# A graph attention layer on eight cores: later loads of x, products ahead of statistics, one store on another queue

## The chip, the cores and the metric

The kernel runs on the 8 cores of one Trainium2 chip. Each core runs the same program on its own share of the rows, and the time is the device time of the slowest core, in microseconds (us). Before the change the median of 3 runs is 190.48 us (189.74 to 190.58). Engines are named TensorE (PE, with its weight loads as PEld), VectorE (DVE), ScalarE (ACT), GpSimd (POOL) and SyncE (SP); L907 is line 907 of the kernel before.

## The reference, cut to what matters

The layer normalises x, applies one hyperbolic graph attention layer over a dense 8192 x 8192 adjacency matrix of zeros and ones, and adds the result to x:

```
h = jnp.maximum(_layernorm(x, axis=-1), 0.0)
logx = logmap0(h, c)                      # arccosh(theta) * y / |y|
Wx = logx[:, 1:] @ W_gcn
h_in = logmap0(proj(expmap0([0, Wx], c), c), c)
h = h_in @ W_att
e = h @ a_att[:F_] + (h @ a_att[F_:]).T
att = softmax(where(adj > 0, e, MASK_FILL), axis=1)
emb = proj(elu(att @ h), c)
out = x + expmap0(sigmoid(logmap0(emb, c)), c)
```

x is 8192 x 256 in float32, adj is int32. Each core computes 1024 of the 8192 output rows and needs all of x and its own 1024 columns of the transposed adjacency matrix.

## The kernel before

The 8192 nodes are 64 tiles of 128. Per tile, VectorE turns 1024 adjacency entries into weights (`mask`, L907: entry > 0 times a power of two of the tile's node), ScalarE and VectorE write the tile's features as a high and a low half in 16 bits (`high`, L483, and `low`, L1058), and TensorE multiplies the features with the masks into PSUM in twelve matmuls (`tile_a`, L769 to L771). A tile's matmuls wait for its mask and its `low`.

The x side runs in chunks of 8 tiles. For each chunk VectorE takes statistics (`bn`, L871, and `mean_sums`, L876), ScalarE applies the ReLU (L472) and the squares (L478), VectorE takes a product of each tile with a vector (`product`, L898) and runs a chain of small steps on 8 columns (`chain`, L935 to L988) with ScalarE's logarithms and exponentials between them.

VectorE's program is a loop over the chunks c = 0 to 7; here one turn is called phase c. Phase c runs `chain(c)`; its small steps are spread among other work, which `fillers(c)` hands out one piece at a time: the 8 masks and 8 `low` of chunk c-1, the statistics of chunk c+2, and the products of chunk c+1. So phase 5 does masks and lows of tiles 32 to 39, statistics of chunk 7 and products of chunk 6. An engine executes its instructions in this written order; an instruction that waits holds up all that stand behind it on its engine.

Two streams of loads feed this. GpSimd's queue brings the adjacency matrix in 16 groups of 4 tiles (L400), cast from int32 to bf16 on the way, into a ring of 10 groups: nine loads are issued at the start, the rest as the ring comes free. SyncE's queue brings x in 8 chunks of 1 MB (L346, L356, L357). Before it issues chunks 3 to 7 SyncE waits for an adjacency group to have landed; which one is in the table `X_AFTER` (L46). So the table spaces the x loads among the adjacency loads.

After the last tile the aggregate is scaled, multiplied with the joined weights (L800) and taken through ELU, sigmoid and the hyperbolic maps, row block by row block. The output leaves in five stores on SyncE's queue (L372), each after a wait for its rows (L371, `rows_ready`).

Of the kernel before, what the change touches and what calls it, by code (L numbers as in the profile page):

```python
# [39 lines left out]
CHUNKS = tuple((a, a + 8) for a in range(0, TILES, 8))  # L40
# [2 lines left out]
RING = 40  # L43
GROUP = 4
GROUPS = TILES // GROUP
X_AFTER = {3: 0, 4: 1, 5: 3, 6: 5, 7: 6}  # L46
WEIGHT_TILES = 4
MEANS = 3
WA = ROWS + 4
# [49 lines left out]
def gnn_kernel(nc, x_nodes, x_rows, adj_a, w_gcn, weights, out):  # L99
    with ExitStack() as ctx:  # L100
# [3 lines left out]
        def sem(name):  # L104
            return ctx.enter_context(nc.semaphore(name))
# [34 lines left out]


        exp_rows, elu_rows, _, agg_rows, xt, spare = [xs[:, i * RT:(i + 1) * RT, :] for i in range(XRING // RT)]


# [117 lines left out]
        rows_ready = sem("rows_ready")  # L262
        stored = sem("stored")
# [26 lines left out]
        def x_chunk(c):  # L290
            a, b = CHUNKS[c]
            return x_nodes[a * P * D:b * P * D].rearrange("(p f) -> p f", p=P)
# [6 lines left out]
        out_v = out.rearrange("(k p) d -> p k d", p=P)  # L299
# [6 lines left out]
        def h_chunk(c):  # L306
            a, b = CHUNKS[c]
            return xs[:, a % XRING:(b - 1) % XRING + 1, :]
# [16 lines left out]
        STORES = ((0, 2), (2, 4), (4, 6)) + tuple((k, k + 1) for k in range(6, RT))  # L325
# [4 lines left out]
        def slots_of(i):  # L330
            a, b = BATCHES[i]
            return slice(a % RT, (b - 1) % RT + 1)
# [3 lines left out]
        def lows_done(eng, tiles):  # L336
            after(eng, low_ready, tiles)
# [3 lines left out]
        @block.sync  # L341
        def _(sp):
            def load_x(c):

                lows_done(sp, CHUNKS[c][1] - XRING)
                sp.dma_start(h_chunk(c).rearrange("p t d -> p (t d)"), x_chunk(c)).then_inc(x_loaded[c], 16)  # L346

            for c in range(len(CHUNKS)):

                if c in X_AFTER:  # L350
                    sp.wait_ge(adj_loaded[X_AFTER[c]], 16)
                if c:
                    load_x(c)
                else:
                    width = HALF * D
                    sp.dma_start(h_chunk(0)[:, 0:HALF, :].rearrange("p t d -> p (t d)"), x_chunk(0)[:, 0:width]).then_inc(x_loaded[0], 16)  # L356
                    sp.dma_start(h_chunk(0)[:, HALF:, :].rearrange("p t d -> p (t d)"), x_chunk(0)[:, width:]).then_inc(x_rest_loaded, 16)  # L357
                    sp.dma_start(att_all, weights[:, 0:DH * D + D]).then_inc(att_loaded, 16)
                    sp.dma_start(wgt_all, weights[:, DH * D + D:]).then_inc(weights_loaded, 16)
            sp.wait_ge(adj_loaded[GROUPS - 1], 16)  # L360
            lows_done(sp, 5 * RT)
            sp.dma_start(xt, xrow_v).then_inc(xt_loaded, 16)
            sp.wait_ge(flag_ready, 1)
            is_wide = sp.value_load(wide_flag[0:1, 0:1])

            def store(i):
                sp.wait_ge(rows_ready, BATCHES[i][1])
                sp.dma_start(out_v[:, slots_of(i), :], xt[:, slots_of(i), :]).then_inc(stored, 16)

            for a, b in STORES:  # L370
                sp.wait_ge(rows_ready, b)  # L371
                sp.dma_start(out_v[:, a:b, :], xt[:, a:b, :]).then_inc(stored, 16)  # L372
            with sp.If(is_wide != 0):
                sp.wait_ge(stored, 16 * len(STORES))
                sp.sem_inc(fast_done, 1)
                for c, (a, b) in enumerate(CHUNKS):
                    sp.dma_start(h32[:, a:b, :].rearrange("p t d -> p (t d)"), x_chunk(c)).then_inc(x_again, 16)
                sp.wait_ge(w_cleared, 1)
                sp.dma_start(w_again[1:P, 0, 0:D - 1], w_gcn[0:P - 1, :]).then_inc(w_loaded, 16)
                sp.dma_start(w_again[:, 1, 0:D - 1], w_gcn[P - 1:D - 1, :]).then_inc(w_loaded, 16)  # L380
                sp.dma_start(xt, xrow_v).then_inc(xt_again, 16)
                for i in range(len(FAST), len(BATCHES)):
                    store(i)
                sp.wait_ge(stored, 16 * (len(STORES) + RT // BRT))
            sp.wait_ge(stored, 16 * len(STORES))
# [77 lines left out]
        def _(act):  # L463
# [166 lines left out]
            def cosh_roots(i):  # L630
                ks = slots_of(i)
                act.wait_ge(sig_norm_log, i + 1)
                for row, scale in ((10, 0.5), (13, -0.5)):
                    act.activation(e8[:, row, ks], e8[:, 9, ks], ACT.Exp, scale=scale).then_inc(sig_norm_ready, 1)

            def cosh_exps(i):
                ks = slots_of(i)
                act.wait_ge(sig_norm_ready, 2 * i + 1)
                for row, scale in ((14, 1.0), (15, -1.0)):
                    act.activation(e8[:, row, ks], e8[:, 10, ks], ACT.Exp, scale=scale).then_inc(cosh_ready, 1)  # L640
# [43 lines left out]
            cosh_log(1)  # L684
            cosh_roots(1)
            cosh_exps(1)

            def work_rows(i):
                elu_stage(i)
                ln_rows(i)  # L690
                theta_rows(i)
                sig_exps(*BATCHES[i])
                sig_logs(*BATCHES[i])
                sigs(*BATCHES[i])
                cosh_log(i)
                cosh_roots(i)
                cosh_exps(i)
# [158 lines left out]
        def _(dve):  # L856
# [45 lines left out]
            def mask(t):  # L902

                if t % GROUP == 0:
                    dve.wait_ge(adj_loaded[t // GROUP], 16)
                edges = mask_tile(t)[:, 0:ROWS]
                dve.tensor_scalar(edges, edges, 0.0, beta[:, t:t + 1], ALU.is_gt, ALU.mult).then_inc(mask_ready, 1)  # L907
# [3 lines left out]
            def variance(c):  # L911

                cs = slice(*CHUNKS[c])
                step.go(dve.tensor_tensor(var[:, cs], st[:, cs, 1], st[:, cs, 4], ALU.subtract))
                step.go(dve.scalar_tensor_tensor(out=gr[:, cs], in0=st[:, cs, 2], scalar=D * LN_EPS, in1=st[:, cs, 5],
                                                 op0=ALU.add, op1=ALU.add))
                yield
                step.settle()
                step.go(dve.tensor_tensor(var[:, cs], var[:, cs], var[:, cs], ALU.mult))
                yield  # L920
                step.settle()
                dve.scalar_tensor_tensor(out=var[:, cs], in0=gr[:, cs], scalar=4.0 / D, in1=var[:, cs],
                                         op0=ALU.mult, op1=ALU.add).then_inc(var_ready, 1)
# [91 lines left out]
            def gram_factor():  # L1015

                dve.wait_ge(w_summed, 1)
                step(dve.tensor_scalar(sc[:, 1:2], scale_ps, -1.0 / (D - 1), -NORM_FLOOR2, ALU.mult, ALU.min))
                dve.reciprocal(sc[:, 1:2], sc[:, 1:2]).then_inc(gram_scale, 1)
                dve.memset(steps[:, 0, :], -1.0).then_inc(bound_step, 1)  # L1020
# [35 lines left out]
            def low(t):  # L1056
                dve.wait_ge(high_ready, t + 1)
                dve.scalar_tensor_tensor(out=g[:, t, 1, :], in0=h_tile(t), scalar=gr[:, t:t + 1], in1=g[:, t, 0, :],  # L1058
                                         op0=ALU.mult, op1=ALU.subtract).then_inc(low_ready, 1)

            def fillers(c):

                if c:
                    for t in range(*CHUNKS[c - 1]):
                        mask(t)
                        yield
                        low(t)
                        yield
                else:
                    gram_factor()  # L1070
                    dve.wait_ge(w_squares, 1)
                    var_1 = variance(1)
                    for t in range(*CHUNKS[0]):
                        product(t)
                        next(var_1, None)
                        yield
                if c == 1:
                    for t in range(*CHUNKS[1]):
                        product(t)
                        yield  # L1080
                if c + 2 < len(CHUNKS):
                    for t in range(*CHUNKS[c + 2]):
                        bn(t)
                        yield
                    mean_sums(c + 2)
                if 0 < c < len(CHUNKS) - 1:
                    for t in range(*CHUNKS[c + 1]):
                        product(t)
                        yield

# [326 lines left out]
```

## Time and profile before

| | before |
|---|---|
| median of 3 runs | 190.48 us |
| profiled execution, its own time | 190.32 us |
| span of the profiled core (the slowest, core 4) | 189.1 us |
| spans of the 8 cores | 187.2 to 189.1 us |
| busy PE / DVE / ACT / POOL | 135.5 / 139.2 / 114.9 / 31.3 us |
| adjacency loads, 16 of 1024 KB | median 45.1 us from issue to landing |
| x loads, 7 of 1024 KB | median 10.1 us from issue to landing |

The span is the time from the first to the last instruction on the profiled core; the run's own time is 1.2 us longer. Busy shares are averages over stages with different limits, so the stages are read one by one: a row of the timeline gives an instruction's start, its length, its engine and line, and in brackets how long its engine stood idle before it and what ended that. A row of a DMA line gives when it was issued and how long it took from the issue to its landing. The granted clock of TensorE is 1.00 at 2.4 GHz and 0.50 at 1.2 GHz.

### The profile page before, as it was taken

Reading aid. Unit: us, or ns where it says so; the run is one execution under the profiler, and the core shown is the slowest. Engines: PE = TensorE matmul, PEld = TensorE weight load, DVE = VectorE, ACT = ScalarE, POOL = GpSimd, SP = SyncE. Lnnn points to the kernel's source line nnn. Section 1 sums busy time; section 2 is a strip of 40 time slices with the busy share of each in tenths; the row PEclk is TensorE's granted clock in tenths of the full one; section 3 lists DMA queues with packets and bytes.
Section 4 is the critical chain, followed back from the end, with each engine's and each line's share of the span. In section 5 each row is a group of like instructions: output and inputs, shape, how many; then the busy total and the mean of one; then the engine's idle time right before and its main releaser. Section 6 shows DMA issues by size and latency. Waiting matters only on the chain.

```text
span 189.1 us, 4137 instructions; the slowest of 8 cores (187.2 to 189.1 us)
## 1 busy us (share of the span) xinstructions
PE 135.5 (72%) x867; PEld 91.0 (48%) x867; DVE 139.2 (74%) x629; ACT 114.9 (61%) x430; POOL 31.3 (17%) x92
## 2 busy tenths in 40 slices
PE   0039009986999999979579999999999979800000
PEld 0038005654666667646346666666666648600000
DVE  0587994999999899719999999698720127994690
ACT  3198789389889589509959979616000024778810
POOL 1490043005017007000700401101000000000000
PEclk9999955999999999999957999999999999875555
DMA  5999999999999999999999999999350000000033
GB/s 119 356 288 185 169 214 237 195 250 166 167 267 178 134 199 245 210 237 167 181 165 162 172 173 137 163 168 170 55 201 3 0 2 2 3 3 0 2 113 116
DMA packets 12206, 28.24 MB, mean 149 GB/s; under 512 B 528, under 2 KB 2576, under 8 KB 11280
## 3 DMA queue, kind: packets, MB, share of 16 engines
q0 software_dynamic: 8448, 16.78, 58.7%
q1 hardware_dynamic: 3728, 11.14, 18.2%
q14 instruction: 21, 0.17, 0.4%
q8 instruction: 9, 0.15, 0.3%
HBM read 43.65 MB, written 1.05 MB: 236 GB/s over the span
## 4 chain that ended last, share of the span: by engine, by line
PE 35%; DVE 19%; DMA 15%; issue 14%; ACT 8%; another core or an unknown queue 3%; DVEq 1%; POOL 1%; ACTq 0%; POOLq 0%
PE psum L769 16%; DMA ring<-adj_a 12%; PE psum L771 8%; PE psum L770 8%; PE psum L800 3%; DVE ring L907 3%; DVE g L1058 3%; DMA xs<-x_nodes 3%; ACT g L483 2%; DVE st L871 2%; DVE junk_v L898 2%; ACT junk_a L478 1%; DVE xs L1257 1%; ACT junk_a L591 1%
## 5 line engine op out<-in xcount | busy, mean ns | idle before, releaser
L769 PE MATMUL psum<-ring,g 128*128 128x512 bf16 x256 | 100.0, 391 | 15.5 <-DVE g L1058 15.2
L771 PE MATMUL psum<-ring,g 128*128 128x259 bf16 x256 | 71.8, 281 | 0.0
L770 PE MATMUL psum<-ring,g 128*128 128x256 bf16 x256 | 71.5, 279 | 0.0
L771 PEld LDWEIGHTS psum<-ring,g 128*128 128x128 f16 x256 | 25.6, 100 | 32.4 <-issue 3.6
L907 DVE TENSOR_SCALAR ring<-ring,s 128x1024 bf16<-128x1024 bf16 x64 | 30.4, 475 | 10.0 <-DMA ring<-adj_a 10.0
L769 PEld LDWEIGHTS psum<-ring,g 128*128 128x128 f16 x256 | 25.7, 100 | 20.2 <-issue 16.7
L472 ACT ACTIVATE xs<-xs,s 128x256 f32<-128x256 f32 x64 | 31.5, 494 | 6.0 <-DVE s L883 5.9
L1058 DVE SCALAR_TENSOR_TENSOR g<-xs,s,g 128x256 f16<-128x256 f32 x64 | 30.2, 472 | 0.1
L483 ACT ACTIVATE g<-xs,s 128x256 f16<-128x256 f32 x64 | 28.1, 495 | 2.9 <-DVE s L986 2.8
L871 DVE BATCH_NORM_STATS2 st<-xs 128x6 f32<-128x256 f32 x64 | 23.5, 412 | 5.7 <-DMA xs<-x_nodes 5.7
L770 PEld LDWEIGHTS psum<-ring,g 128*128 128x128 f16 x256 | 25.4, 99 | 3.9
L478 ACT ACTIVATE junk_a<-xs 128x255 bf16<-128x255 f32 x64 | 25.6, 401 | 0.0
L898 DVE SCALAR_TENSOR_TENSOR junk_v<-xs,v 128x255 bf16<-128x255 f32 x64 | 23.8, 419 | 0.5 <-DVE sc L1053 0.3
L578 ACT ACTIVATE xs<-psum,sc 128x512 f32<-128x512 f32 (+1 forms) x4 | 2.0, 582 | 22.9 <-PE psum L771 22.9
L429 POOL CAST ring<-s 128x8 bf16<-128x8 f32 x8 | 2.0, 250 | 81.2 <-DVE s L988 81.2
L400 POOL DMA_DIRECT2D ring<-adj_a x16 | 12.5, 785 | 6.1 <-DMA xs<-x_nodes 5.6
L472 ACT ACTIVATION_READ_ACCUMULATOR xs<-xs,s 128x1 f32 x64 | 12.0, 187 | 0.0
L478 ACT ACTIVATION_READ_ACCUMULATOR junk_a<-xs 128x1 f32 x64 | 11.9, 187 | 0.0
L727 PE MATMUL psum<-ring 128*128 128x256 f32 x4 | 2.0, 666 | 12.3 <-DVE ring L1006 12.3
L502 ACT ACTIVATE s<-s 128x8 f32<-128x8 f32 x8 | 1.7, 209 | 14.2 <-DVE s L947 14.2
L1128 DVE TENSOR_REDUCE sc<-psum 3x1 f32<-3x128 f32 x1 | 0.3, 279 | 10.9 <-PE psum L777 10.9
L800 PE MATMUL psum<-wj,xs 128*128 128x257 f32 x32 | 7.8, 407 | 0.0
(145 smaller groups left out, 142.3 us busy)
## 6 DMA issues: line engine op xcount, KB each, us to landing
ring<-adj_a POOLq DMA_DIRECT2D x16, 1024.0 KB, 45.1
xs<-x_nodes SPq DMA_DIRECT2D x7, 1024.0 KB, 10.1
xs<-x_nodes SPq DMA_DIRECT2D x2, 512.0 KB, 6.1
xs<-x_rows SPq DMA_DIRECT2D x1, 1024.0 KB, 5.4
out_rows<-xs SPq DMA_DIRECT2D x3, 256.0 KB, 2.5
ring<-weights SPq DMA_DIRECT2D x1, 384.0 KB, 6.9
ring<-weights SPq DMA_DIRECT2D x1, 256.0 KB, 7.3
out_rows<-xs SPq DMA_DIRECT2D x2, 128.0 KB, 3.2
```

The lines of the kernel that those rows point to most:

```text
L400: pool.dma_start(ring[:, slots, 0:ROWS], adj_group(q)).then_inc(adj_loaded[q], 16)
L472: act.activation(h_tile(t), h_tile(t), ACT.Relu, bias=nsum[:, t:t + 1], scale=2.0, accum_out=hs[:, t:t + 1]).then_inc(h_ready, 1)
L478: act.activation(junk_a[:, t % 2, 1:D], h_tile(t)[:, 1:D], ACT.Square, accum_out=ny2[:, t:t + 1]).then_inc(h_squared, 1)
L483: act.activation(g[:, t, 0, :], h_tile(t), ACT.Copy, scale=gr[:, t:t + 1]).then_inc(high_ready, 1)
L769: pe.matmul(acc_a[h][0], lhs, mask[:, ROWS_B:ROWS_B + BANK], **flags)
L770: pe.matmul(acc_b[h], lhs, mask[:, 0:ROWS_B], **flags)
L771: i = pe.matmul(acc_a[h][1], lhs, mask[:, ROWS_B + BANK:ROWS + MEANS], **flags)
L800: i = pe.matmul(zp[k % ZBUFS], agg[:, h, rows], wj[:, h, :], start=(h == 0), stop=(h == DH - 1))
L871: stats.go(dve.bn_stats(st[:, t, :], h_tile(t)))
L898: dve.scalar_tensor_tensor(out=junk_v[:, t % 2, 1:D], in0=h_tile(t)[:, 1:D], scalar=1.0, in1=v[:, 1:D], op0=ALU.mult, op1=ALU.mult, accum_ ...
L907: dve.tensor_scalar(edges, edges, 0.0, beta[:, t:t + 1], ALU.is_gt, ALU.mult).then_inc(mask_ready, 1)
L1058: dve.scalar_tensor_tensor(out=g[:, t, 1, :], in0=h_tile(t), scalar=gr[:, t:t + 1], in1=g[:, t, 0, :], op0=ALU.mult, op1=ALU.subtract).the ...
```

## The change

Three edits, and no instruction more or less in the part up to the last tile.

```
-X_AFTER = {3: 0, 4: 1, 5: 3, 6: 5, 7: 6}
+X_AFTER = {3: 1, 4: 3, 5: 5, 6: 7, 7: 9}
...
-            for a, b in STORES:
+            for a, b in STORES[:-1]:
...
+            a, b = STORES[-1]
+            act.wait_ge(rows_ready, b)
+            act.dma_start(out_v[:, a:b, :], xt[:, a:b, :]).then_inc(stored, 16)
...
-                if c == 1:
-                    for t in range(*CHUNKS[1]):
+                if 0 < c < len(CHUNKS) - 1:
+                    for t in range(*CHUNKS[c if c == 1 else c + 1]):
                         product(t)
                         yield
...
-                if 0 < c < len(CHUNKS) - 1:
-                    for t in range(*CHUNKS[c + 1]):
+                if c == 1:
+                    for t in range(*CHUNKS[2]):
                         product(t)
                         yield
```

The first edit lets x chunks 3 to 7 wait for adjacency groups 1, 3, 5, 7 and 9 instead of 0, 1, 3, 5 and 6. The second takes the last of the five stores from SyncE's queue and puts it on ScalarE's, behind ScalarE's last computation. The third changes the order within VectorE's phases 2 to 6: the products of the next chunk come ahead of the statistics of the chunk after it. Phase 1 has products of chunk 1, statistics of chunk 3, products of chunk 2 before and now; phases 0 and 7 are as they were.

On VectorE, the end of phase 5 and the start of phase 6 before (L871 are the statistics of chunk 7, L898 the products of chunk 6, L972 to L988 the last steps of the chain, L907 the first mask of phase 6):

```order
L976 TENSOR_SCALAR s<-s 128x8
L871 BN_STATS st<-xs 128x6
L979 TENSOR_SCALAR s<-s 128x8
L871 BN_STATS st<-xs 128x6
L983 TENSOR_TENSOR s<-s 128x8
L871 BN_STATS st<-xs 128x6
L986 TENSOR_TENSOR s<-s 128x8
L988 RECIPROCAL s<-s 128x8
L871 BN_STATS st<-xs 128x6 x5
L876 SCALAR_TENSOR_TENSOR s<-st 128x8
L898 SCALAR_TENSOR_TENSOR junk_v,s<-xs,v 128x255 x8
L907 TENSOR_SCALAR ring<-ring,s 128x1024
```

The same place now; the lines are three numbers further down (L874 for L871, L901 for L898, L910 for L907):

```order
L979 TENSOR_SCALAR s<-s 128x8
L901 SCALAR_TENSOR_TENSOR junk_v,s<-xs,v 128x255
L982 TENSOR_SCALAR s<-s 128x8
L901 SCALAR_TENSOR_TENSOR junk_v,s<-xs,v 128x255
L986 TENSOR_TENSOR s<-s 128x8
L901 SCALAR_TENSOR_TENSOR junk_v,s<-xs,v 128x255
L989 TENSOR_TENSOR s<-s 128x8
L991 RECIPROCAL s<-s 128x8
L901 SCALAR_TENSOR_TENSOR junk_v,s<-xs,v 128x255 x5
L874 BN_STATS st<-xs 128x6 x8
L879 SCALAR_TENSOR_TENSOR s<-st 128x8
L910 TENSOR_SCALAR ring<-ring,s 128x1024
```

The products have moved in among the chain's last steps, and the eight statistics with their sum stand as one block right before the next phase's first mask.

On SyncE's queue, the x loads with their waits and the stores now (L346 are x chunks 1 to 7, the first two of them without a wait):

```order
L346 DMA xs<-x_nodes 128x2048 x2
L346 DMA xs<-x_nodes 128x2048 [waits adj_loaded1]
L346 DMA xs<-x_nodes 128x2048 [waits adj_loaded3]
L346 DMA xs<-x_nodes 128x2048 [waits adj_loaded5]
L346 DMA xs<-x_nodes 128x2048 [waits adj_loaded7,low_ready]
L346 DMA xs<-x_nodes 128x2048 [waits adj_loaded9,low_ready]
L362 DMA xs<-x_rows 128x8x256 [waits adj_loaded15,low_ready]
L364 TENSOR_LOAD wide_flag [waits flag_ready]
L372 DMA out_rows<-xs 128x2x256 [waits rows_ready] x3
L372 DMA out_rows<-xs 128x256 [waits rows_ready]
```

Of the two stores of one row block each that stood here at the end, one is left; the other is on ScalarE, behind its last exponential.

## Rows read from the trace of the kernel before

**Rows 1.** The head of the profile page.

```profile
span 189.1 us, 4137 instructions; the slowest of 8 cores (187.2 to 189.1 us)
```

**Rows 2.** PE's timeline: start us, length us, operation, idle before and its end.

```profile
47.34 0.38 PE L769 MATMUL psum<-ring,g 128*128 128x512 bf16 x1 [1.51 <-DVE g L1058]
...
95.53 0.59 PE L769 MATMUL psum<-ring,g 128*128 128x512 bf16 x1 [3.11 <-DVE g L1058]
...
112.37 0.38 PE L769 MATMUL psum<-ring,g 128*128 128x512 bf16 x1
...
154.62 0.27 PE L771 MATMUL psum<-ring,g 128*128 128x259 bf16 x1
```

**Rows 3.** PE in two windows: window, busy us, granted clock, DMA share, GB/s.

```profile
95.00:96.00 1.00, 0.47 (x2) 0.50 1.14 172
...
102.00:103.00 1.00, 1.00 (x9) 1.00 1.11 158
```

**Rows 4.** DVE's timeline: masks that waited for an adjacency group.

```profile
31.95 0.48 DVE L907 TENSOR_SCALAR ring<-ring,s 128x1024 bf16<-128x1024 bf16 x1 [2.43 <-DMA ring<-adj_a]
...
65.01 0.49 DVE L907 TENSOR_SCALAR ring<-ring,s 128x1024 bf16<-128x1024 bf16 x1 [0.69 <-DMA ring<-adj_a]
...
84.18 0.49 DVE L907 TENSOR_SCALAR ring<-ring,s 128x1024 bf16<-128x1024 bf16 x1 [4.93 <-DMA ring<-adj_a]
```

**Rows 5.** Line L346, x chunk 3, chunks 4 and 5, chunks 6 and 7.

```profile
L346 SPq DMA_DIRECT2D xs<-x_nodes x1: 328/328/328, 23.0 to 23.0; - x1
DMA to landing us min/median/max: 9.8/9.8/9.8
...
L346 SPq DMA_DIRECT2D xs<-x_nodes x2: 328/328/328, 31.9 to 48.2; - x2
DMA to landing us min/median/max: 10.1/10.1/10.1
...
L346 SPq DMA_DIRECT2D xs<-x_nodes x2: 328/328/328, 65.0 to 74.9; - x2
DMA to landing us min/median/max: 9.8/10.3/10.9
```

**Rows 6.** Line L400, adjacency group 9: issue at 31.2 us and time to landing.

```profile
L400 POOL DMA_DIRECT2D ring<-adj_a x1: 822/822/822, 31.2 to 31.2; - x1
DMA to landing us min/median/max: 65.6/65.6/65.6
```

**Rows 7.** DVE's timeline: the first statistics, mask or product of a stretch.

```profile
40.11 0.73 DVE L871 BATCH_NORM_STATS2 st<-xs 128x6 f32<-128x256 f32 x2
...
60.63 0.48 DVE L907 TENSOR_SCALAR ring<-ring,s 128x1024 bf16<-128x1024 bf16 x1
...
68.86 0.42 DVE L871 BATCH_NORM_STATS2 st<-xs 128x6 f32<-128x256 f32 x1
...
75.08 0.48 DVE L907 TENSOR_SCALAR ring<-ring,s 128x1024 bf16<-128x1024 bf16 x1
...
87.87 0.42 DVE L871 BATCH_NORM_STATS2 st<-xs 128x6 f32<-128x256 f32 x1
...
94.50 0.48 DVE L907 TENSOR_SCALAR ring<-ring,s 128x1024 bf16<-128x1024 bf16 x1
...
101.95 0.42 DVE L871 BATCH_NORM_STATS2 st<-xs 128x6 f32<-128x256 f32 x1
...
105.25 0.42 DVE L898 SCALAR_TENSOR_TENSOR junk_v<-xs,v 128x255 bf16<-128x255 f32 x1
...
108.03 0.47 DVE L907 TENSOR_SCALAR ring<-ring,s 128x1024 bf16<-128x1024 bf16 x1
```

**Rows 8.** ACT's timeline in phase 5: the chain's first logarithm, with the idle time ahead.

```profile
97.50 0.21 ACT L502 ACTIVATE s<-s 128x8 f32<-128x8 f32 x1 [2.17 <-DVE s L947]
```

**Rows 9.** The last piece of the chain of waits; the last store's issue, line L372.

```profile
183.71 0.48 DVE xs L1257
...
L372 SPq DMA_DIRECT2D out_rows<-xs x1: 1377/1377/1377, 184.4 to 184.4; - x1
```

## The prediction

> **What bounds the kernel now.** I read the page's head first: a span of 189.1 us [rows 1] in an execution of 190.32 us, so 1.2 us lie around it; the median of the runs is 0.16 us higher. Then I read TensorE's timeline, looking for idle time ahead of a tile's first matmul. Tile 8 starts at 47.34 after 1.51 us of idleness, tile 32 at 95.53 after 3.11, each released by VectorE's `low` [rows 2]. From tile 32 on nothing stops TensorE: tile 40 starts at 112.37 and the last matmul ends at 154.62 + 0.27 = 154.89. Tiles 40 to 63 thus take 42.5 us, 1.77 each. Tiles 32 to 39 took 112.37 - 95.53 = 16.8 instead of 8 x 1.77 = 14.2; the windows say why: behind the long idle stretch the granted clock is 0.50, and 1.00 again at 102 [rows 3]. So the end of TensorE's work is set by the last tile that it had to wait for, plus 2.7 us of slow clock.
>
> Next, what held VectorE. Three masks stood waiting for an adjacency group: 2.43 us for group 1, 0.69 for group 5, 4.93 for group 7 [rows 4]. That is 8.05 us, and all of it lies ahead of tile 32.
>
> Last, the two load streams. SyncE issues an x chunk as soon as its adjacency group has landed, so the issue times date the groups: group 0 at 23.0, group 1 at 31.9, group 3 at 48.2, group 5 at 65.0 [rows 5]; group 7 is masked at 84.18, so it landed at about 84.1; group 9 lands at 31.2 + 65.6 = 96.8 [rows 6]. Chunk 7, issued at 74.9, needs some 10 us, so almost nothing but adjacency loads runs after 84.1: groups 8 and 9 take (96.8 - 84.1) / 2 = 6.35 us each. From 23.0 to 96.8 nine groups and five x chunks landed: 73.8 - 9 x 6.35 = 16.6, so one x chunk pushes the adjacency stream back by 3.3 us. An x chunk takes 9.8 to 10.9 us to land; I use 10.1.
>
> **The order of the loads.** By group 1, 3, 5, 7 and 9 one, one, one, two and one x chunks fewer have gone ahead than before. The groups then land at 31.9 - 3.3 = 28.6, 48.2 - 3.3 = 44.9, 65.0 - 3.3 = 61.7, 84.1 - 6.6 = 77.5 and 96.8 - 3.3 = 93.5. The x chunks behind them land 10.1 later: chunk 3 at 38.7, chunk 4 at 55.0, chunk 5 at 71.8, chunk 6 at 87.6, chunk 7 at 103.6. Before, chunk 7 was there at about 84.7. No byte is saved; waits for adjacency are exchanged for waits for x.
>
> The Trainium skill (DMA: Bandwidth & Descriptors, "Queues, rings and completion order") says that each DMA engine takes turns between the queues that have work, a packet at a time. By that rule the later x chunks still slow the adjacency stream as much as they did, and the trace agrees: 10 us for a chunk beside adjacency loads that were issued long before it [rows 5]. Were the queues served in order of issue, chunk 7 would land behind four more groups, at 93.5 + 4 x 6.35 = 118.9, and the time would be over 200 us; no row looks like that.
>
> **The order on VectorE.** Products (8 in 108.03 - 105.25 = 2.8 us) and statistics with their sum (105.25 - 101.95 = 3.3 us, a few chain steps included) [rows 7] change places in phases 2 to 6, so the edit costs no VectorE time by itself. It lets the statistics ask for x 2.8 us later. Behind a waiting statistic stand the next phase's masks and lows, and behind these TensorE. ScalarE's ReLUs of that chunk begin later, at the phase's end, and three of them stand ahead of the next chain's first logarithm on ScalarE; ScalarE stood idle for 2.17 us ahead of that logarithm [rows 8], which hides it. Without that cover it would cost up to the 2.8 us of the products. GpSimd's variance waits for the same statistics, and its next adjacency loads are issued some 3 us later; a load is issued far ahead of its turn (group 9 by 65.6 us [rows 6]), so this costs nothing either.
>
> Phase by phase:
> - Phase 1: the wait of 2.43 goes. Statistics of chunk 3, at 40.11 before, are reached at 37.7, but chunk 3 lands at 38.7. Shift: -1.4. Tile 8 starts at 45.9 (TensorE was free at 45.83).
> - Phase 2: chunk 4 (55.0) is there when it is asked for, about 3.3 ahead of the next phase. Phase 3 starts at 60.63 - 1.4 = 59.2; tile 16 at about 60.3.
> - Phase 3: group 5 is there, 0.69 saved. Statistics at 68.86 - 0.69 - 1.4 + 2.8 = 69.6; chunk 5 lands at 71.8, a wait of 2.2. Phase 4 starts at 71.8 + 3.3 = 75.1, where it was before (75.08).
> - Phase 4: its second group was asked for at 84.18 - 4.93 = 79.25; group 7 lands at 77.5, so 4.93 go. Statistics at 87.87 - 4.93 + 2.8 = 85.7; chunk 6 lands at 87.6, a wait of 1.9. Phase 5 starts at 90.9 instead of 94.50.
> - Phase 5: group 9 (93.5) is asked for at 95.1. Statistics at 101.95 - 3.6 + 2.8 = 101.2; chunk 7 lands at 103.6, a wait of 2.4. Phase 6 starts at 106.9 instead of 108.03.
>
> So 8.05 us of waits for adjacency become 7.5 us of waits for x (1.0, 2.2, 1.9, 2.4), and VectorE is only 1.1 us ahead at phase 6. TensorE gains more. A tile can start 95.53 - 94.50 = 1.03 after its phase. Tile 24 starts at 76.1 (TensorE free at 60.3 + 14.2 = 74.5, 1.6 idle), tile 32 at 91.9 (free at 90.3, 1.6 idle), tile 40 at 107.9 (free at 106.1, 1.8 idle). The single gap of 3.11 is spread over three shorter ones. The gap of 1.51 left the clock up (a matmul of 0.38 us behind it), that of 3.11 did not (0.59) [rows 2, 3]; 1.8 is nearer to 1.51, so I keep the clock at 1.00. Tile 40 then starts 112.37 - 107.9 = 4.5 us earlier. From there TensorE runs through as it did: the end is 107.9 + 42.5 = 150.4. Group 15 at 96.8 + 6 x 6.35 = 134.9 is no bound for that, and the work behind the last tile moves as a whole.
>
> **The store.** VectorE ends the last row at 183.71 + 0.48 = 184.19 and SyncE issues its store at 184.4, a call of 1.38 us [rows 9]. ScalarE is idle by then and could issue at once, 0.2 earlier; how long its call takes no row shows. The nearest is this call: between a gain of 1.4 and a loss of 1.4. I take 0, since the issue time of 184.4 is so near to the row's end that the queue was hardly in the way.
>
> The Trainium skill (DMA: Bandwidth & Descriptors, "Issuing engines are not separate DMA queues") says that another issuing engine saves only the time of the issue. By that the sum could be better by at most those 1.4 us, and no run here shows it yet.
>
> **Sum.** 190.3 - 4.5 = 185.8 for the profiled execution, 186.0 as a median.
>
> **Rivals.**
> - Less waiting for x: if the chunks land sooner than 10.1 us after their groups, or the groups sooner, every us comes off directly until TensorE runs without a gap: 45.9 + 56 x 1.77 = 145.0, 9.9 us less, 180.4. For it: the gaps are all small. Against it: ten microseconds in all of [rows 5]. A part of it, below 184, has 0.12.
> - The clock falls in one of the gaps. Before tile 24 or 32 that costs little, since the next gap takes it up; before tile 40 it costs the 2.7 us: 188.7. Chance 0.13.
> - The exchange comes out even: the waits for x eat the gap that went, within 0.5% of 190.5 (about what a measurement of this kernel tells from no change). Chance 0.09.
> - Slower: chunk 7 comes late enough that TensorE waits over 3 us before tile 40 and the clock falls there. From a landing at 103.6 + 4.5 - 2.7 = 105.4 on, each us costs one. If every adjacency group of the new order keeps its old landing time, that is chunk 7 at 96.8 + 10.1 = 106.9, phase 6 starts at 110.2, tile 40 at 111.2, and the end is 111.2 + 42.5 + 2.7 = 156.4: 191.8. For it: only 1.8 us of margin. Against it: the adjacency groups would have to ignore a missing x chunk. Chance 0.12.
>
> **How the numbers follow.** The forecast, 184 to 187.5, has 0.54. Faster: 0.54 + 0.12 + 0.13 = 0.79; same 0.09; slower 0.12. The range from 183.0 to 191.0 takes in the clock, the even case, part of the slow side and both ends of the store.
>
> **What would show it.** The masks' waits for adjacency up to 90 us are gone, and statistics of chunks 5, 6 and 7 wait about 2 us each for x instead. TensorE has three gaps under 2.2 us between 74 and 108 at a clock of 1.00, tile 40 starts near 108, and the last matmul ends near 150. I am wrong if x chunks land over 11.5 us after their groups, if the group 9 lands after 95, if the clock falls in the last gap, or if the store on ScalarE lands over a microsecond later than now.

## The result, and the profile of the changed kernel

The changed kernel takes 187.84 us (median of four runs, 187.34 to 188.52), beside 190.18 us for four runs of the kernel before on the same chip. The ratio is 0.9877, with a 95% interval of 0.985 to 0.9904: faster by about 1.2%. The forecast was 186.0 us against 190.48, a gain of 4.5. The direction came as worked out, and of the size about half: 190.18 - 187.84 = 2.3 us. The profiled execution took 187.34 us; that of before took 190.3. The medians below are over all executions of a run, the ratios over its fast ones alone.

The first view is the table of spans and granted clocks by core.

```profile
core 0: 185.9 us, clock 0.916
...
core 2: 185.9 us, clock 0.908
...
core 4: 185.4 us, clock 0.905
```

Core 4 was the slowest core before, with 189.1 us [rows 1], and the forecast was worked out on its rows. It is at 185.4 us now, and cores 0 and 2 have taken its place. This is no lasting trait of a core: in the execution of 188.52 us core 4 is the slowest again, with 187.3, and in the 53 executions of the kernel before that were timed beside the runs below each of the eight cores was the slowest at least twice. The two sides have to be read apart: on core 4 one sees whether the steps came true, on cores 0 and 2 what sets the time.

The page's table of costly groups (page of core 5, with 185.8 us close to the slowest) shows the exchange of waits. After the bar stand the busy time, the mean, the idle time ahead of the group and what ended it.

```profile
L910 DVE TENSOR_SCALAR ring<-ring,s 128x1024 bf16<-128x1024 bf16 x64 | 30.4, 475 | 3.4 <-DMA ring<-adj_a 3.4
L874 DVE BATCH_NORM_STATS2 st<-xs 128x6 f32<-128x256 f32 x64 | 22.8, 410 | 12.7 <-DMA xs<-x_nodes 12.5
```

The same two groups on the page of the kernel before, of core 4:

```profile
L907 DVE TENSOR_SCALAR ring<-ring,s 128x1024 bf16<-128x1024 bf16 x64 | 30.4, 475 | 10.0 <-DMA ring<-adj_a 10.0
...
L871 DVE BATCH_NORM_STATS2 st<-xs 128x6 f32<-128x256 f32 x64 | 23.5, 412 | 5.7 <-DMA xs<-x_nodes 5.7
```

The masks' waits for adjacency are 3.4 us here in place of 10.0, the statistics' waits for x 12.7 in place of 5.7. The two pages are of different cores, and these sums hold waits of the first 25 us and behind 110 us too, so they do not say whether VectorE waits less in the stretch that the change is about.

VectorE's timeline of core 4 in the changed kernel, the first statistics of chunks 3, 5, 6 and 7 with the idle time ahead in brackets:

```profile
38.94 0.75 DVE L874 BATCH_NORM_STATS2 st<-xs 128x6 f32<-128x256 f32 x2 [0.60 <-DMA xs<-x_nodes]
...
71.80 2.71 DVE L874 BATCH_NORM_STATS2 st<-xs 128x6 f32<-128x256 f32 x8 [1.30 <-DMA xs<-x_nodes]
...
88.09 1.73 DVE L874 BATCH_NORM_STATS2 st<-xs 128x6 f32<-128x256 f32 x5 [2.41 <-DMA xs<-x_nodes]
...
103.30 2.71 DVE L874 BATCH_NORM_STATS2 st<-xs 128x6 f32<-128x256 f32 x8 [0.86 <-DMA xs<-x_nodes]
```

These took the place of the mask waits of [rows 4]; no mask of that core waits for adjacency before 123 us any more. The same rows of core 2:

```profile
40.53 0.75 DVE L874 BATCH_NORM_STATS2 st<-xs 128x6 f32<-128x256 f32 x2 [2.00 <-DMA xs<-x_nodes]
...
73.96 2.71 DVE L874 BATCH_NORM_STATS2 st<-xs 128x6 f32<-128x256 f32 x8 [1.87 <-DMA xs<-x_nodes]
...
90.49 1.73 DVE L874 BATCH_NORM_STATS2 st<-xs 128x6 f32<-128x256 f32 x5 [2.64 <-DMA xs<-x_nodes]
...
105.49 2.71 DVE L874 BATCH_NORM_STATS2 st<-xs 128x6 f32<-128x256 f32 x8 [0.65 <-DMA xs<-x_nodes]
```

Each chunk is about two microseconds later there. Between 25 and 110 us VectorE's waits for loads came to 8.05 us on core 4 before [rows 4]; now these rows give 0.60 + 1.30 + 2.41 + 0.86 = 5.17 on core 4 and 2.00 + 1.87 + 2.64 + 0.65 = 7.16 on core 2. So VectorE does wait less, by 2.9 us on core 4, but by only 0.9 on a core that sets the time.

Line L346 (the x loads) on core 2, chunk 7 alone, and then on core 4:

```profile
L346 SPq DMA_DIRECT2D xs<-x_nodes x1: 328/328/328, 95.1 to 95.1; - x1
DMA to landing us min/median/max: 10.3/10.3/10.3
```

```profile
L346 SPq DMA_DIRECT2D xs<-x_nodes x1: 328/328/328, 93.3 to 93.3; - x1
DMA to landing us min/median/max: 9.9/9.9/9.9
```

Chunk 7 lands at 95.1 + 10.3 = 105.4 us on core 2 and at 93.3 + 9.9 = 103.2 on core 4. TensorE's timeline of core 4, the first matmuls of tiles 8, 24, 32 and 40:

```profile
46.19 0.38 PE L772 MATMUL psum<-ring,g 128*128 128x512 bf16 x1 [1.62 <-DVE g L1061]
...
75.74 0.38 PE L772 MATMUL psum<-ring,g 128*128 128x512 bf16 x1 [0.28 <-DVE g L1061]
...
92.46 0.38 PE L772 MATMUL psum<-ring,g 128*128 128x512 bf16 x1 [2.48 <-DVE g L1061]
...
108.08 0.38 PE L772 MATMUL psum<-ring,g 128*128 128x512 bf16 x1
```

And of core 2, tiles 8, 32 and 40:

```profile
47.77 0.38 PE L772 MATMUL psum<-ring,g 128*128 128x512 bf16 x1 [3.31 <-DVE g L1061]
...
94.86 0.38 PE L772 MATMUL psum<-ring,g 128*128 128x512 bf16 x1 [2.11 <-DVE g L1061]
...
109.44 0.38 PE L772 MATMUL psum<-ring,g 128*128 128x512 bf16 x1 [0.47 <-DVE g L1061]
```

Of core 0, tiles 32 and 40:

```profile
95.18 0.38 PE L772 MATMUL psum<-ring,g 128*128 128x512 bf16 x1 [2.27 <-DVE g L1061]
...
109.47 0.38 PE L772 MATMUL psum<-ring,g 128*128 128x512 bf16 x1 [0.19 <-DVE g L1061]
```

Tile 40 starts 4.3 us earlier than before on core 4 (112.37 in [rows 2]), and 1.4 us later than that on core 2. From there TensorE runs through on both, so the last matmul starts at 150.3 on core 4 and at 151.7 on core 2; before, the latest of the eight cores was core 4 with 154.62. At the last matmul the slowest core therefore gains 2.9 us in place of the 4.3 of core 4. (Of these 4.3 the span of core 4 shows 189.1 - 185.4 = 3.7: the work behind the last matmul's start took 35.1 us there instead of 34.5.) The profiled execution gained 190.3 - 187.34 = 3.0, and the medians 2.3, since this execution of the changed kernel was the fastest of its four.

Where do the 2.9 us lie? Core 2 starts tile 32 at 94.86, only 0.7 before core 4 of the kernel before (95.53). The rest lies in tiles 32 to 39: 16.8 us before, part of them at a granted clock of 0.50, and 109.44 - 0.47 - 94.86 = 14.1 on core 2 now, at 1.00, with the 0.47 of idle time on top. So much of the gain on the core that sets the time is a clock that did not fall: behind the gap ahead of tile 32 it fell on seven of the eight cores before, and on core 4 alone now. And chunk 7 holds up tile 40 there by only 0.47 us, on core 0 by 0.19: TensorE itself was busy until 108.97 on core 2, because tile 32 had waited for chunk 6, which landed at 79.3 + 11.1 = 90.4.

### The profile page after: what moved, and what is told of

It is laid out like the page before. It is cut to its first block, busy times and chain, and to the rows that moved or that the text cites. A ratio compares the mean times of both kernels' runs of the same rounds, so it can differ in the third digit from the quotient of the medians.

```text
span 185.8 us, 4137 instructions; the slowest of 8 cores (183.8 to 185.9 us)
## 1 busy us (share of the span) xinstructions
PE 133.4 (72%) x867; PEld 90.4 (49%) x867; DVE 139.3 (75%) x629; ACT 115.8 (62%) x430; POOL 32.1 (17%) x92
## 4 chain that ended last, share of the span: by engine, by line
DMA 35%; PE 27%; another core or an unknown queue 17%; DVE 6%; issue 4%; ACT 3%; POOL 2%; DVEq 1%; SPq 0%; ACTq 0%; POOLq 0%
DMA ring<-adj_a 26%; PE psum L772 11%; DMA xs<-x_nodes 9%; PE psum L774 6%; PE psum L773 6%; PE psum L803 4%; POOL ring L400 2%; DVE st L874 1%; DVE xs L1260 1%; ACT junk_a L591 1%; DVE xs L1189 1%; ACT xs L612 1%; PE psum L789 1%; ACT xs L617 1%
## 5 line engine op out<-in xcount | busy, mean ns | idle before, releaser
L772 PE MATMUL psum<-ring,g 128*128 128x512 bf16 x256 | 98.7, 385 | 13.0 <-DVE g L1061 13.0
L774 PE MATMUL psum<-ring,g 128*128 128x259 bf16 x256 | 71.0, 278 | 0.0
L773 PE MATMUL psum<-ring,g 128*128 128x256 bf16 x256 | 70.7, 276 | 0.0
L774 PEld LDWEIGHTS psum<-ring,g 128*128 128x128 f16 x256 | 25.3, 99 | 31.5 <-issue 2.1
L772 PEld LDWEIGHTS psum<-ring,g 128*128 128x128 f16 x256 | 25.4, 99 | 17.4 <-issue 14.2
L910 DVE TENSOR_SCALAR ring<-ring,s 128x1024 bf16<-128x1024 bf16 x64 | 30.4, 475 | 3.4 <-DMA ring<-adj_a 3.4
L874 DVE BATCH_NORM_STATS2 st<-xs 128x6 f32<-128x256 f32 x64 | 22.8, 410 | 12.7 <-DMA xs<-x_nodes 12.5
L773 PEld LDWEIGHTS psum<-ring,g 128*128 128x128 f16 x256 | 25.2, 98 | 3.6
L901 DVE SCALAR_TENSOR_TENSOR junk_v<-xs,v 128x255 bf16<-128x255 f32 x64 | 24.5, 417 | 0.4 <-issue 0.2
L400 POOL DMA_DIRECT2D ring<-adj_a x16 | 12.3, 775 | 6.8 <-DMA xs<-x_nodes 6.7
L730 PEld LDWEIGHTS psum<-ring 128*128 128x128 f32 x4 | 1.2, 323 | 13.5 <-issue 13.4
```

The costliest lines, as they stand in the source:

```text
L400: pool.dma_start(ring[:, slots, 0:ROWS], adj_group(q)).then_inc(adj_loaded[q], 16)
L772: pe.matmul(acc_a[h][0], lhs, mask[:, ROWS_B:ROWS_B + BANK], **flags)
L773: pe.matmul(acc_b[h], lhs, mask[:, 0:ROWS_B], **flags)
L774: i = pe.matmul(acc_a[h][1], lhs, mask[:, ROWS_B + BANK:ROWS + MEANS], **flags)
L874: stats.go(dve.bn_stats(st[:, t, :], h_tile(t)))
L901: dve.scalar_tensor_tensor(out=junk_v[:, t % 2, 1:D], in0=h_tile(t)[:, 1:D], scalar=1.0, in1=v[:, 1:D], op0=ALU.mult, op1=ALU.mult, accum_ ...
```

## The experiments

The theory going in: the new table of releases brings the adjacency groups forward, but only pays when the products no longer stand behind the statistics that wait for x; the landing of chunk 7 then sets tile 40 and with it the end. The rivals: one part does all of it alone; the store does some of it; the landing of chunk 7 has slack. Every ratio is against runs of the kernel before on the same chip.

**The table of releases alone.**

```
-X_AFTER = {3: 0, 4: 1, 5: 3, 6: 5, 7: 6}
+X_AFTER = {3: 1, 4: 3, 5: 5, 6: 7, 7: 9}
```

> Only the table of the x waits is changed; statistics still stand ahead of products in phases 2 to 6, and all stores are on SyncE's queue. My theory: the later x is paid for in full, because the statistics ask for chunks 5, 6 and 7 some 2.8 us (eight products) sooner than in the changed kernel while the chunks land when they did there. Phase 6 then starts 2 to 3 us later than in the changed kernel, and the time is 189.5 to 191, about that of the kernel before (190.2). Rival (the table alone does it, the order is idle): 187.8, as the changed kernel.

Measured: 191.94 us, ratio 1.0074 (1.0042 to 1.0105), a little slower than before. The waits of VectorE on its slowest core, core 3 (total, times, longest):

```profile
DVE st L871 <- DMA xs<-x_nodes: 16.3, 7, 6.4
...
DVE ring L907 <- DMA ring<-adj_a: 0.3, 1, 0.3
```

The waits for adjacency are gone by the table alone. But in this order the products for the next chunk come after the statistics, so what the statistics lose in waiting for x the products and all behind them lose as well. VectorE's last wait for x of that core and TensorE's tile 40, from their timelines:

```profile
105.41 0.43 DVE L871 BATCH_NORM_STATS2 st<-xs 128x6 f32<-128x256 f32 x1 [2.95 <-DMA xs<-x_nodes]
```

```profile
112.50 0.38 PE L769 MATMUL psum<-ring,g 128*128 128x512 bf16 x1 [2.47 <-DVE g L1058]
```

Chunk 7 lands at 105.4, as on core 2 of the changed kernel, and tile 40 starts 3.1 us later than it does there, 112.50 to 109.44. VectorE's waits between 25 and 110 us come to 9.2 us on this core, against 7.16 on core 2 of the changed kernel: with the order, the products run while the load is under way. So the table without the order costs time.

**The order alone** (the two product blocks of `fillers` as in the change, the old table, the old store).

```
-                if c == 1:
-                    for t in range(*CHUNKS[1]):
+                if 0 < c < len(CHUNKS) - 1:
+                    for t in range(*CHUNKS[c if c == 1 else c + 1]):
...
-                if 0 < c < len(CHUNKS) - 1:
-                    for t in range(*CHUNKS[c + 1]):
+                if c == 1:
+                    for t in range(*CHUNKS[2]):
```

> Only the order of products and statistics is changed; the x waits and stores are those of before. My theory: VectorE has the same work between the same waits for adjacency groups 1, 5 and 7 (2.4, 0.7 and 4.9 us), so masks and lows do not move: 190.2, within 0.6 of before. Rival (the order alone frees VectorE or ScalarE): 188 to 189.

Measured: 189.93 us, ratio 0.9973 (0.9946 to 1.0001): within what can be told from no change. VectorE on core 2 of this kernel, from the waits and then from the timeline:

```profile
DVE ring L907 <- DMA ring<-adj_a: 11.0, 7, 4.3
```

```profile
85.53 0.48 DVE L907 TENSOR_SCALAR ring<-ring,s 128x1024 bf16<-128x1024 bf16 x1 [4.31 <-DMA ring<-adj_a]
```

The long mask wait of [rows 4], 4.93 before 84.18, is still there with 4.31. Neither half does it; together they give 1.2%.

**The store alone, and the change without the store.** The first has only the diff below, on the kernel before; the second is the changed kernel with that diff taken back.

```
-            for a, b in STORES:
+            for a, b in STORES[:-1]:
...
+            a, b = STORES[-1]
+            act.wait_ge(rows_ready, b)
+            act.dma_start(out_v[:, a:b, :], xt[:, a:b, :]).then_inc(stored, 16)
```

> Only the last store is moved to ScalarE's queue. My theory: SyncE's queue was free 0.2 us behind the last row, so within 0.3 us of before. Rival 1 (ScalarE's first store of the program is slow): 0.5 to 1.4 us slower than before, which would explain a part of the two us that the forecast missed. Rival 2 (the long last call on SyncE was on the path): 0.5 to 1.4 us faster.

> The changed kernel with its last store back on SyncE's queue. My theory: within 0.3 us of the changed kernel's 187.8. Rival 1 (the store on ScalarE costs): 186.4 to 187.3. Rival 2 (the store on ScalarE is a good part of the gain): 188.3 to 189.2.

Measured: the store alone 190.99 us, ratio 1.0016 (0.9986 to 1.0047); the change without it 188.0 us, ratio 0.9877 (0.9841 to 0.9913), the ratio of the whole change. In the changed kernel's trace the moved store on core 2 reads:

```profile
L689 ACTq DMA_DIRECT2D out_rows<-xs x1: 378/378/378, 181.3 to 181.3; - x1
DMA to landing us min/median/max: 2.8/2.8/2.8
```

The call takes 0.38 us; the last call of SyncE took 1.38 on core 4 before [rows 9]. That long call is no rule, though: before, it took 1.35 to 1.70 us on cores 2, 4 and 7, and no store call of the other five cores took over 0.42. No time comes from the move in either pair. The Trainium skill (DMA: Bandwidth & Descriptors, "Issuing engines are not separate DMA queues") says that another issuing engine saves only the time of issuing; the trace agrees on the three cores with a long call, by about 1 us of issue, and the time of the kernel shows not even that.

**Chunk 7 one group later.**

```
-X_AFTER = {3: 1, 4: 3, 5: 5, 6: 7, 7: 9}
+X_AFTER = {3: 1, 4: 3, 5: 5, 6: 7, 7: 10}
```

> The changed kernel with x chunk 7 behind adjacency group 10 instead of 9. My theory: the landing of chunk 7 sets phase 6, phase 6 sets tile 40, and from there TensorE runs through to the end, so each us of chunk 7 costs one. Without chunk 7 beside it group 10 lands 6.35 us after group 9, so chunk 7 lands 6.3 us later, TensorE stands over 5 us ahead of tile 40 and its clock falls there (2.7 us, as before tile 32 in the kernel before): 6 to 9 us more than 187.8, that is 194 to 197. Rival (chunk 7 has slack, the path runs through the adjacency groups): within 1 us of 187.8.

Measured: 197.6 us, ratio 1.0341 (1.0289 to 1.0393), slower. Core 4, line L346 for chunk 7, then its first statistics, TensorE's tile 40, and TensorE's window behind it (window, busy time, count, granted clock, DMA share, GB/s):

```profile
L346 SPq DMA_DIRECT2D xs<-x_nodes x1: 328/328/328, 100.6 to 100.6; - x1
DMA to landing us min/median/max: 10.3/10.3/10.3
```

```profile
110.99 2.39 DVE L874 BATCH_NORM_STATS2 st<-xs 128x6 f32<-128x256 f32 x7 [7.33 <-DMA xs<-x_nodes]
```

```profile
114.94 0.58 PE L772 MATMUL psum<-ring,g 128*128 128x512 bf16 x1 [5.70 <-DVE g L1061]
```

```profile
116.00:118.00 2.00, 2.00 (x8) 0.50 1.11 142
```

On core 4 the chunk lands 110.9 - 103.2 = 7.7 us later than in the changed kernel, tile 40 starts 114.94 - 108.08 = 6.9 later, and the granted clock behind the gap of 5.70 is 0.50. The last matmul of that core starts at 159.94, which is 9.6 later than in the changed kernel: the 6.9 of tile 40 plus the 2.7 that the forecast put on a fallen clock. By the ratios, 1.0341 and 0.9877, the whole kernel loses 4.6 points, some 8.8 us. This is the chain that was claimed, at work: landing of chunk 7, phase 6, tile 40, end. It is also the mechanism of the prediction's slower rival, with its price. It shows what a later chunk 7 costs, and not that a sooner one would pay: the 0.47 us ahead of tile 40 on core 2 say that it could pay little by itself.

**Chunks 6 and 7 one group sooner.**

```
-X_AFTER = {3: 1, 4: 3, 5: 5, 6: 7, 7: 9}
+X_AFTER = {3: 1, 4: 3, 5: 5, 6: 6, 7: 8}
```

> The changed kernel with x chunks 6 and 7 behind groups 6 and 8 instead of 7 and 9. My theory: the load stream as a whole is the limit up to phase 6; chunks 6 and 7 land some 6 us sooner, groups 7 and 9 some 3.3 us later, so waits of about 2.5 and 1 us for x turn into waits of about 1.5 and 1 us for adjacency: 187.0 to 187.9. Rival (only the x landings are on the path): phase 6 starts 2.5 us or more sooner, 185 to 186.

Measured: 189.02 us, ratio 0.9895 (0.9864 to 0.9926): no gain over the change. Core 0 shows what becomes of sooner loads. VectorE's mask that waits longest and TensorE's tile 40 there:

```profile
99.11 0.49 DVE L910 TENSOR_SCALAR ring<-ring,s 128x1024 bf16<-128x1024 bf16 x1 [2.50 <-DMA ring<-adj_a]
```

```profile
110.21 0.38 PE L772 MATMUL psum<-ring,g 128*128 128x512 bf16 x1 [2.17 <-DVE g L1061]
```

Line L400, adjacency group 9 of that core:

```profile
L400 POOL DMA_DIRECT2D ring<-adj_a x1: 819/819/819, 32.3 to 32.3; - x1
DMA to landing us min/median/max: 66.7/66.7/66.7
```

The masks wait for adjacency again, 2.50 us in phase 5, until group 9 lands at 32.3 + 66.7 = 99.0, and tile 40 starts at 110.21. In the changed kernel that group lands at 95.7 on this core. It is later on all eight cores, by 1.2 to 5.9 us. An x chunk that is sent sooner holds up the adjacency groups that are under way beside it. The Trainium skill (DMA: Bandwidth & Descriptors, "Queues, rings and completion order") says that each DMA engine takes turns, a packet at a time, between the queues that have work; the trace agrees, with a group 9 that lands 3.3 us later on core 0 where chunks 6 and 7 are released one group earlier.

**The products of chunk 2 ahead of the statistics of chunk 3 too** (phase 1, the one phase where the change leaves a wait for x ahead of products).

```
-                    for t in range(*CHUNKS[c if c == 1 else c + 1]):
+                    for t in range(CHUNKS[c if c == 1 else c + 1][0], CHUNKS[c + 1][1]):
...
-                if c == 1:
-                    for t in range(*CHUNKS[2]):
-                        product(t)
-                        yield
```

> The changed kernel with the products of chunk 2 ahead of the statistics of chunk 3 in phase 1 as well. My theory: the wait of 2 us for x chunk 3 goes and tile 8 starts some 2 us sooner, but chunks 5, 6 and 7 land when they did and the waits for them grow by as much: 187.3 to 188.1, as the changed kernel. Rival (what is lost in phase 1 is lost for good): 185.7 to 186.4.

Measured: 188.43 us, ratio 0.9894 (0.9842 to 0.9947): nothing to be had. VectorE's timeline of core 7 has no wait for chunk 3 left, and a longer one for chunk 5:

```profile
73.25 2.71 DVE L874 BATCH_NORM_STATS2 st<-xs 128x6 f32<-128x256 f32 x8 [2.74 <-DMA xs<-x_nodes]
```

What is saved early is waited for at the next chunk, as the loads come when they come.

**Eight matmuls of 512 columns ahead of tile 32**, into a bank that is not read there, to keep TensorE busy in the gap (work is added, none left out).

```
+                if t == 32:
+                    for _ in range(8):
+                        pe.matmul(psum[:, 6, :], g[:, 0, 0, 0:P], g[:, 0, :, :].rearrange("p s d -> p (s d)"), start=True, stop=True)
```

> The changed kernel with eight matmuls of 512 columns more ahead of tile 32 on TensorE, into a bank that nobody reads; they take about 1.7 us of the gap there. My theory: on cores whose gap was over 2.3 us the clock fell and tiles 32 to 39 took up to 2.7 us longer (15.6 instead of 14.0 on one core), and such a core is at times the slowest of the eight. With the gap filled the clock stays, and the time is 186.8 to 187.6, with less spread. Rival (the slow clock is taken up by the wait ahead of tile 40): 187.8 or some tenths more, as the fill also delays cores whose gap was short.

Measured: 187.98 us, ratio 0.986 (0.9808 to 0.9912): not to be told from the change. TensorE's timeline of core 4, the gaps at tiles 32 and 40:

```profile
92.45 0.38 PE L772 MATMUL psum<-ring,g 128*128 128x512 bf16 x1 [0.26 <-DVE g L1064]
...
107.71 0.38 PE L772 MATMUL psum<-ring,g 128*128 128x512 bf16 x1 [1.15 <-DVE g L1064]
```

In the changed kernel that core idled 2.48 us ahead of 92.46 and then ran tiles 32 to 39 in 108.08 - 92.46 = 15.6 us. With the gap filled they take 107.71 - 1.15 - 92.45 = 14.1 us, so a clock was won back, 1.5 us of it; but TensorE then waits 1.15 at tile 40, which starts only 0.4 earlier. A fallen clock at tile 32 was hidden behind chunk 7. Whether the slowest core can be helped in this way the runs leave open, since core 2 of the changed kernel does not lose the clock there (109.44 - 0.47 - 94.86 = 14.1 us for the same tiles).

**Work for TensorE ahead of the wait.** If what stands behind the wait is what counts, then the masks and low parts of the next chunk's first two tiles belong ahead of the waiting statistics as well (phases 2 to 5).

```
+            EARLY = 2
...
-                    for t in range(*CHUNKS[c - 1]):
+                    for t in range(CHUNKS[c - 1][0] + (EARLY if 3 <= c <= 6 else 0), CHUNKS[c - 1][1]):
...
+                if 2 <= c <= 5:
+                    for t in range(CHUNKS[c][0], CHUNKS[c][0] + EARLY):
+                        mask(t)
+                        yield
+                        low(t)
+                        yield
```

> The changed kernel with the masks and lows of the next chunk's first two tiles moved ahead of the statistics that wait for x, at the ends of phases 2 to 5 (1.75 us of VectorE work each time). My theory: the waits for x chunks 5, 6 and 7 shrink by up to 1.75 us each, and tiles 32 and 40 no longer stand behind the eight statistics, so TensorE's gaps ahead of them go and its clock stays up; what is left is the adjacency stream: 185.8 to 187.0. Rival (the load stream is the limit through phase 5 whatever VectorE does first): masks wait for groups 8 and 10 instead, and the time is 187.5 to 188.4.

Measured: 186.56 us, ratio 0.9767 (0.9715 to 0.982). The interval does not touch the 0.985 to 0.9904 of the change, though the two were not timed side by side; by the ratios it is 1.1 points, some 2 us, faster than the change. TensorE on core 7, the slowest one there: the only gap over 0.2 us in its timeline of 55 to 116 us, which stands ahead of tile 42, the first tile behind the statistics of chunk 7; then two windows.

```profile
110.04 0.38 PE L772 MATMUL psum<-ring,g 128*128 128x512 bf16 x1 [0.69 <-DVE g L1061]
```

```profile
90.00:100.00 10.00, 10.00 (x71) 1.00 1.08 183
100.00:110.00 10.00, 9.34 (x65) 1.00 1.06 205
```

TensorE runs through tiles 24, 32 and 40 at the full clock; five of the eight cores show no gap over 0.2 us between 55 and 116 us. VectorE now asks for the adjacency earlier, and two of its masks on that core wait for it:

```profile
88.86 0.49 DVE L910 TENSOR_SCALAR ring<-ring,s 128x1024 bf16<-128x1024 bf16 x1 [2.23 <-DMA ring<-adj_a]
...
104.52 0.49 DVE L910 TENSOR_SCALAR ring<-ring,s 128x1024 bf16<-128x1024 bf16 x1 [1.58 <-DMA ring<-adj_a]
```

Another gap stands later on that core, behind a wait of VectorE for ScalarE of 3.13 us:

```profile
123.91 0.38 PE L772 MATMUL psum<-ring,g 128*128 128x512 bf16 x1 [1.51 <-DVE g L1061]
```

So the next limit is no longer a load alone.

**Both of the last orders together** (the early masks, and the products of chunk 2 ahead of the statistics of chunk 3; the diffs are those above).

> The same, and the products of chunk 2 ahead of the statistics of chunk 3 in phase 1, which by itself gave nothing. My theory: VectorE comes 2 us sooner into phase 2, and with less standing behind the x waits a part of it now lasts: 0 to 0.7 us under the kernel with early masks alone. Rival (the loads set it): the same time as that kernel.

Measured: 186.86 us, ratio 0.9779 (0.9738 to 0.982), the same as with the early masks alone. Nothing is left in the order of phase 1.

## Why the prediction was right, and where it was not

- **The mask waits go, waits for x come.** Right in kind and place. On core 4 the landings were 71.7, 88.0 and 103.2 for chunks 5, 6 and 7, against 71.8, 87.6 and 103.6 in the prediction; the waits were 1.30, 2.41 and 0.86, against 2.2, 1.9 and 2.4, and with chunk 3 they came to 5.17 us instead of 7.5. The table makes this exchange alone, as its own run showed.
- **TensorE gains more than VectorE, since the products stand ahead.** That the products have to stand ahead is shown: the table without the order lost 0.7%. On the cores that set the time, TensorE's larger gain is in great part the clock, as worked out above; the prediction had this term too, as eight tiles of 14.2 in place of 16.8 us. It counted one gap too few in the kernel before: core 4 also idled ahead of tile 28, when group 7 came.

```profile
85.28 0.38 PE L769 MATMUL psum<-ring,g 128*128 128x512 bf16 x1 [1.51 <-DVE g L1058]
```

- **Tile by tile on core 4.** Tiles 24, 32 and 40 started at 75.74, 92.46 and 108.08, against 76.1, 91.9 and 107.9. The starts agree within 0.6 us, the gaps do not: 0.28, 2.48 and none, where about 1.6 to 1.8 each were foretold. TensorE was still at work until 75.46, not 74.5, and behind the gap of 2.48 the clock fell. That the next gap takes up a clock lost at tile 32 was said among the rivals, and is what happened: tile 40 at 108.08 hung on TensorE's slow tiles, and with the gap filled it started 0.4 earlier. That it lies within 0.2 us of the forecast is luck in part, as it came by another path. The reading that kept the clock at 1.00, a first matmul of 0.38 us, does not tell either: the one at 92.46 took 0.38, and from 94 us on the clock was 0.50.
- **The gap ahead of tile 8** was put at 0.1 us and is 1.62 on core 4 and 3.31 on core 2. It moves the end little, as the later phases wait for loads anyway; the run with phase 1 mended gained nothing.
- **The store: 0.** Right, by two runs.
- **The step that failed: the landings of chunks 6 and 7, 87.6 and 103.6, on the cores that set the time.** The terms were worked out on one core of one execution, and the time is that of the latest of eight. On core 4 they held. On core 2 chunk 6 landed at 90.4, 2.8 us later than the term says, and tile 32 started at 94.86 in place of 91.9; chunk 7 landed at 105.4, 1.8 late, and tile 40 started at 109.44 in place of 107.9. Core 0 has nearly the same rows. Both count: with chunk 7 in time tile 40 would still have stood behind TensorE's own work until 108.97. Those 1.5 us of tile 40 are what the profiled execution missed (187.34 in place of 185.8). The median missed by 1.8, as this execution lies 0.5 below its median, where the forecast had put 0.2. Adjacency group 9 came 3.6 us earlier on core 4 (96.8 to 93.2, where 3.3 was foretold), but only 2.3 earlier on core 0 and 1.9 on core 2; at 95.7 on core 0 it is past the 95 that the prediction named as a sign of being wrong. The rows of before would have shown a part of it for core 0, where group 9 landed at 98.0, and nothing for core 2, where it landed at 96.8 as on core 4. Why the earlier groups help some cores less is not settled; no run took it apart.
- **The slower rival**, chunk 7 after 105.4 and a gap of over 3 us ahead of tile 40, did not come. Chunk 7 did land at 105.4 on core 2, but the gap was 0.47 us, as TensorE was late itself. The run with a later chunk 7 shows the mechanism and its price of 9.6 us on core 4.
- **The range.** 187.84 us lies outside the 184 to 187.5 that the forecast itself was given, and inside the range of 183.0 to 191.0, which had been made wide for a fallen clock and an even exchange. The miss came by neither, so that it lies inside is luck in part.
- **The rival of less waiting for x**, 180.4 at its end, did not come; the runs with sooner chunks and with phase 1 show why: a wait taken from one stream of loads came back at the other, or at the next chunk. The early masks then did get some 2 us more (1.1 points) with the same table of releases, so the loads were not the whole bound: the order of the work around the waits was a part of it.

## What to carry to other kernels

When an engine has to wait for a load, look at what stands behind the waiting instruction: with the same table of releases the time was 0.7% over that of before while the products stood behind the waits, 1.2% under it with the products ahead, and 1.1 points lower still when the first masks went ahead as well. A change of load times and a change of order can each be worth nothing or less alone and pay together, so time them in both halves. Work a forecast out on the latest core for each landing that it uses, not only on the core that was slowest, since the slowest core changes from one execution to the next.

## What the runs showed of the hardware

- The same load lands up to 2.5 us apart on the eight cores of one execution, each counted from its own core's start: group 9 between 93.2 and 95.7 us in the changed kernel, 96.7 to 98.0 before.
- A gap of 2.48 us on core 4 was followed by a granted clock of 0.50, one of 2.11 on core 2 at the same tile was not. TensorE's windows behind them, core 4 first:

```profile
94.00:95.00 1.00, 1.00 (x4) 0.50 0.96 147
```

```profile
96.00:97.00 1.00, 1.00 (x9) 1.00 1.13 188
```

- The length of the gap alone does not decide it. Core 3 of the kernel before idled 3.10 us ahead of tile 32 and stayed at 1.00, where core 4 idled 3.11 and fell; core 3's matmul and a window behind it:

```profile
96.69 0.38 PE L769 MATMUL psum<-ring,g 128*128 128x512 bf16 x1 [3.10 <-DVE g L1058]
```

```profile
98.00:100.00 2.00, 2.00 (x16) 1.00 1.11 178
```

- A store call from ScalarE took 0.37 to 0.38 us on all eight cores. SyncE's last call for the same rows took 1.35 to 1.70 on three cores before and at most 0.42 on the other five. The move had no effect on the time that the runs could tell.
